# Choosing the 256 best tokens: from blocks of four tiles to a schedule tile by tile

## The chip, the cores and the metric

One kernel runs on one core of a Trainium2 chip. The time is that of the device for one execution, in microseconds, and the median of three executions stands for the kernel.

## What is computed

The program is a chain of four layers over 2048 tokens of width 512, all in float32: a gated linear attention, a layer of 16 experts, a linear attention with a relu feature map, and a layer that works on the 256 best tokens alone. The change touches the seam between the last two. After the third layer each token has `x` (the residual row, 512 wide) and its layer norm, which is the input of the fourth. The part that matters:

```
def _layernorm(x, axis=-1, eps=1e-05):
    m = jnp.mean(x, axis=axis, keepdims=True)
    v = jnp.var(x, axis=axis, keepdims=True)
    return (x - m) / jnp.sqrt(v + eps)
...
scores = jnp.einsum('btd,d->bt', hidden_states, w_router)   # hidden_states is the layer norm of x
_, idx = jax.lax.top_k(scores, k)                           # k = 256 of 2048
idx = jnp.sort(idx, axis=-1)
sel = hidden_states[b, idx]
...
output = hidden_states.at[b, idx].set(gated.reshape(B, k, D))
x = x + output
```

A token is chosen when fewer than 256 tokens stand ahead of it: those with a higher score, and those with the same score and a lower number. The kernel finds that by comparing scores with scores, all against all.

## The kernel before

The tokens are 16 tiles of 128 (`NT`), in 4 blocks of 4 tiles (`NB`, `BT`); a token is a partition. `rows[:, t, :]` holds of tile `t` the residual `x` in columns 0 to 511, its layer norm in 512 to 1023, then the score, then a root mean square. The five engines each run a list written out by hand in the function `linear_attention`; they meet by semaphores alone, and each takes its own list in order.

**The product.** For each tile TensorE multiplies the feature rows `out_t` by the folded matrix `kvo` (L1708: four products, each of which runs as two instructions, so 8 rows a tile in the trace) into one of three PSUM banks, then VectorE adds it to the residual (`residual`, L1753) and takes mean and variance (L1755, L1758). In between TensorE spreads the inverse denominators of the next block (`inverses`, L1682, two on tiles 0 and 2 of each block but the last), and VectorE multiplies them by the features (`quotient`, L1767).

**The scores.** At the end of a block GpSimd computes the inverse deviation of its four tiles (L1598, L1599), VectorE a shift (L1775), ScalarE the four normalised rows (`norm`, L1617), VectorE the dot product of each with the router weights (`score`, L1786), ScalarE a diagonal matrix of each tile's scores (`diagonals`, L1627), and TensorE a product with ones that puts the 128 scores of a tile in a row, the same on each partition (`spread`, L1665). Block n fills PSUM bank n.

**The comparisons.** Once block n is spread, it is compared with every tile `u` up to its end: one instruction compares the scores of tile `u`, a scalar for each partition, with up to 512 spread scores, writes a bfloat16 matrix of ones and zeros and sums its rows into `higher` (VectorE, L1799). Ties within a tile take an instruction of their own (L1811). Twelve of the comparisons are ScalarE's, two instructions each (Sign L1637, Relu L1643). TensorE sums the columns of each matrix (`count`, L1674, one small product for 128 columns), since "u is higher than v" tells of both. All comparisons of the last block, and ScalarE's of the third, come after the last tile's statistics.

**After that.** VectorE adds the parts, compares with 256 (L1838 to L1844), works out the place of each chosen token, and makes for each tile a one-hot matrix of 256 columns (L1857) from which TensorE gathers the token numbers (L1740). The next stage fetches the chosen rows by these numbers from `rows_kept`, a copy in DRAM that SyncE stores block by block (L1568). SyncE's list goes on with the first eight weight chunks of the next stage (L1573), then the rows of the output (L1577) that GpSimd adds up (`bases`, L1592: two SBUF rows, one sum). Each of the two buffers `base` is written again once the DMA of its last content has landed.

## Time and profile before

| | us |
|---|---|
| median of 3 runs | 1142.77 |
| lowest to highest | 1142.71 to 1144.14 |
| the profiled execution | 1138.39 |
| its span in the trace | 1136.6 |
| mean granted clock of TensorE, as a share of full speed | 0.958 |
| TensorE products busy | 1029.5 (91% of the span) |
| VectorE busy | 469.6 (41%) |
| ScalarE busy | 259.5 (23%) |
| GpSimd busy | 186.9 (16%) |

All times in the rows are counted from the span's start. The stage of the change, `linear_attention`, takes the stretch from 776 to 911 us; after it the last layer follows without overlap, since all engines meet at the end of a block of the program. A share over the whole span says little of this stage.

### The profile page before, as it was taken

Reading aid. Unit: us, or ns where it says so; the run is one execution under the profiler, and the core shown is the slowest. Engines: PE = TensorE matmul, PEld = TensorE weight load, DVE = VectorE, ACT = ScalarE, POOL = GpSimd, SP = SyncE. Lnnn points to the kernel's source line nnn. Section 1 sums busy time; section 2 is a strip of 40 time slices with the busy share of each in tenths; the row PEclk is TensorE's granted clock in tenths of the full one; section 3 lists DMA queues with packets and bytes.
Section 4 is the critical chain, followed back from the end, with each engine's and each line's share of the span. In section 5 each row is a group of like instructions: output and inputs, shape, how many; then the busy total and the mean of one; then the engine's idle time right before and its main releaser. Section 6 shows DMA issues by size and latency. Waiting matters only on the chain. (4 is left out here: it accounts for less than half of the span.)

```text
span 1136.6 us, 10816 instructions
## 1 busy us (share of the span) xinstructions
PE 1029.5 (91%) x3920; PEld 603.0 (53%) x3920; DVE 469.6 (41%) x974; ACT 259.5 (23%) x551; POOL 186.9 (16%) x240
## 2 busy tenths in 40 slices
PE   6799899999979999999999999998877469898998
PEld 3444444644467666677534444444323258675775
DVE  5585855556222222221053333104566935772001
ACT  2215243610001121211112111111114422452000
POOL 2212111003700000000035624310024310000000
PEclk9899999999989999999999999999989579998999
DMA  9700000302577666675233202000384534222440
GB/s 356 292 1 0 1 1 0 141 19 84 197 242 227 211 215 216 224 220 174 65 120 112 74 3 72 0 1 28 68 265 111 149 121 145 78 93 75 148 148 18
DMA packets 52997, 133.93 MB, mean 118 GB/s; under 512 B 5280, under 2 KB 21920, under 8 KB 50256
## 3 DMA queue, kind: packets, MB, share of 16 engines
q1 hardware_dynamic: 42784, 106.43, 29.7%
q0 software_dynamic: 5664, 18.35, 4.8%
q10 hardware_dynamic: 4496, 8.46, 1.9%
q8 instruction: 31, 0.51, 0.2%
q14 instruction: 22, 0.18, 0.1%
HBM read 95.20 MB, written 38.29 MB: 117 GB/s over the span
## 5 line engine op out<-in xcount | busy, mean ns | idle before, releaser
L746 PE MATMUL ps<-arena 128*128 128x256 f32 x640 | 142.5, 382 | 9.1 <-DVE arena L1205 9.1
L746 PEld LDWEIGHTS ps<-arena 128*128 128x128 f32 x640 | 122.4, 192 | 33.0 <-issue 16.8
L2105 PE MATMUL ps<-arena,xnt 128*128 128x256 f32 x448 | 102.3, 387 | 4.2 <-DVE arena L2252 2.8
L2105 PEld LDWEIGHTS ps<-arena,xnt 128*128 128x128 f32 x448 | 86.7, 195 | 19.8 <-issue 5.8
L1144 PE MATMUL ps<-arena 128*128 128x512 f32 (+1 forms) x192 | 86.7, 600 | 0.0
L1262 POOL DMA_INDIRECT arena<-expert_out,small x32 | 34.6, 1081 | 270.7 <-DMA expert_out<-arena 261.6
L1708 PE MATMUL ps<-arena 128*128 128x512 f32 x128 | 64.2, 657 | 15.1 <-DVE rows L1753 15.1
L1218 DVE TENSOR_TENSOR arena<-ps,arena 128x256 f32<-128x256 f32 x32 | 13.6, 424 | 138.4 <-ACT arena L1171 138.4
L746 PE MATMUL ps<-xnt,arena 128*128 128x512 f32 x160 | 69.7, 592 | 0.0
L463 PE MATMUL ps<-arena,xnt 128*128 128x512 f32 x128 | 58.3, 600 | 2.1 <-DVE arena L662 1.9
L455 PE MATMUL ps<-arena 128*128 128x512 f32 x128 | 57.3, 595 | 1.0 <-ACT arena L384 1.0
L1391 PE MATMUL ps<-arena,rows 128*128 128x512 f32 x128 | 57.4, 592 | 0.0
L1144 PEld LDWEIGHTS ps<-arena 128*128 128x128 f32 (+1 forms) x192 | 35.2, 189 | 41.5 <-issue 41.5
L1420 PE MATMUL ps<-xnt,arena 128*128 128x512 f32 x128 | 56.9, 592 | 0.0
L1414 PE MATMUL ps<-arena,xnt 128*128 128x512 f32 x128 | 55.6, 592 | 0.0
L1708 PEld LDWEIGHTS ps<-arena 128*128 128x128 f32 x128 | 26.1, 211 | 51.5 <-issue 30.9
L746 PEld LDWEIGHTS ps<-xnt,arena 128*128 128x128 f32 x160 | 30.3, 190 | 37.4 <-issue 37.3
L1455 DVE TENSOR_TENSOR arena<-ps,arena 128x512 f32<-128x512 f32 x16 | 11.1, 691 | 93.5 <-PE ps L1420 93.3
L812 PE MATMUL ps<-arena 128*128 128x512 f32 (+1 forms) x96 | 45.1, 620 | 4.0 <-DVE arena L854 4.0
L463 PEld LDWEIGHTS ps<-arena,xnt 128*128 128x128 f32 x128 | 23.5, 190 | 35.9 <-issue 28.9
L959 POOL DMA_INDIRECT expert_in<-rows,small x32 | 31.4, 980 | 67.9 <-DVEq L1009 58.4
L1420 PEld LDWEIGHTS ps<-xnt,arena 128*128 128x128 f32 x128 | 24.3, 190 | 30.6 <-issue 30.6
(317 smaller groups left out, 1392.1 us busy)
## 6 DMA issues: line engine op xcount, KB each, us to landing
xnt<-in_chunks_dram SPq DMA_DIRECT2D x48, 512.0 KB, 3.4
arena<-in_w_expert_dram SPq DMA_DIRECT2D x16, 1408.0 KB, 6.4
arena<-in_w_expert_dram SPq DMA_DIRECT2D x16, 768.0 KB, 5.2
rows_kept<-rows SPq DMA_DIRECT2D x4, 2052.0 KB, 12.5
expert_in<-arena SPq DMA_DIRECT2D x1, 8192.0 KB, 33.9
arena<-expert_in SPq DMA_DIRECT2D x64, 128.0 KB, 6.4
expert_out<-arena ACTq DMA_DIRECT2D x16, 512.0 KB, 6.5
out_dram<-arena SPq DMA_DIRECT2D x16, 256.0 KB, 2.0
```

The costliest lines, as they stand in the source:

```text
L455: mm = pe.matmul(ps[:, i, :], ot[:, i % 2, j, :], w_og[:, j, :], start=False, stop=(j == KT - 1))
L463: pe.matmul(ps[:, i, :], xnt[n % 2][:, j, i * P:(i + 1) * P], w_ig[:, j, :], start=(j == 0), stop=False)
L746: mm = pe.matmul(out, w[:, j, lo:lo + P], x[:, j, :], start=(j == 0), stop=(j == KT - 1))
L812: mm = pe.matmul(k.ps[:, outer.bank(("down", n, i)), :], k.h_shared[n % 2][0:FROWS[m], m, i * P:(i + 1) * P], down[0:FROWS[m], m, :], star ...
L959: pool.indirect_dma_start(out=k.expert_in[:, :], out_offset=bass.IndirectOffsetOnAxis(ap=k.give[slot][:, t:t + 1], axis=0), in_=rows[:, t, ...
L1144: mm = pe.matmul(ps[:, down_bank[a], :], k.he[p][0:FROWS[m], m, a * P:(a + 1) * P], w[0:FROWS[m], m, :], start=(m == 0), stop=(m == FM - 1))
L1262: pool.indirect_dma_start(out=k.taken[q % 8], out_offset=None, in_=k.expert_out[:, :], in_offset=bass.IndirectOffsetOnAxis(ap=k.take[slot] ...
L1391: mm = pe.matmul(ps[:, j, :], rows[:, t, D + j * P:D + (j + 1) * P], kt[:, t % 2, :], start=(t == 0), stop=(t == NT - 1), skip_group_check ...
L1414: mm = pe.matmul(bank(("Q", n, m)), w_q[:, j, m * P:(m + 1) * P], xnt[n % 2][:, j, :], start=(j == 0), stop=(j == KT - 1))
L1420: mm = pe.matmul(bank(("K", n, i)), xnt[n % 2][:, j, i * P:(i + 1) * P], w_k[:, j, :], start=(j == 0), stop=(j == KT - 1))
L1708: mm = pe.matmul(bank(("out", n, i)), out_t[n % 2][:, m, i * P:(i + 1) * P], kvo[:, m, :], start=(m == 0), stop=(m == KT - 1))
L2105: mm = pe.matmul(bank((what, i))[:, hh * SEL:(hh + 1) * SEL], chunk(what, i)[:, j, hh * P:(hh + 1) * P], ht[:, j, :], start=(j == 0), stop ...
```

## The change

Selection goes tile by tile. The dot product is taken from the raw row `x` right after its statistics, and the score is worked out as (dot product − mean × sum of the weights) × inverse deviation, so it no longer waits for the normalised row. GpSimd computes the deviation of one tile at a time. Each tile is compared with the scores spread before it and its own: for each tile `u` there is one piece for the earlier tiles of its own block ("part"), one for itself ("own", where ties are taken by a mask), one of 512 columns for each full block 1, 2 before it ("bank", VectorE), and one for block 0 (ScalarE, `compare`, for u from 4 to 15, counted by `count_lower` with a factor of −1). Rows are stored by tile, the `slot` row for the one-hot matrices is bfloat16, the small arrays move from `small` to `arena`, `base` gets a place at the end of the arena, and SyncE's wait for the last stores at the end of the stage is dropped.

```
+    one, minus = put(1).bitcast(BF16)[:, 0:1], put(1).bitcast(BF16)[:, 0:1]
+    assert put.at <= k.arena_size - 2 * D
+
+    def banks(u):
+
+        return [("bank", u, b) for b in range(1, u // BT)]
+
+    def near(u):
+
+        return ([("part", u, u // BT)] if u % BT else []) + [("own", u, u // BT)]
+
+    order = []
+    for t in range(NT):
+        order += (near(t - 2) if t >= 2 else []) + (banks(t - 1) if t else [])
+    order += near(NT - 2) + banks(NT - 1) + near(NT - 1)
+    place_of = {piece: q for q, piece in enumerate(order)}
+
+    def columns(piece):
+        what, u, b = piece
+        return {"bank": (b * BW, (b + 1) * BW), "part": (b * BW, u * P), "own": (u * P, (u + 1) * P)}[what]
 
     tasks = []
...
-                sp.wait_ge(s["score_out"], (n + 1) * BT)
-                sp.wait_ge(s["rms_out"], n + 1)
-                sp.dma_start(k.kept.rearrange("(t p) d -> p t d", p=P)[:, n * BT:(n + 1) * BT, :],
-                             rows[:, n * BT:(n + 1) * BT, :]).then_inc(k.rows_stored, 16)
+                for i in range(BT):
+                    t = n * BT + i
+                    sp.wait_ge(s["rms_out"], n + 1)
+                    sp.wait_ge(s["norm_out"], t + 1)
+                    sp.dma_start(k.kept[t * P:(t + 1) * P, :], rows[:, t, :]).then_inc(k.rows_stored, 16)
...
-            for i in range(2):
-                sp.wait_ge(k.base_in[i], 16 * (NT // 2))
...
+            pool.tensor_copy(slot, c(k, "slot")).then_inc(s["slot_out"], 1)
+
+            def base_row(t):
+                pool.wait_ge(s["norm_out"], t + 1)
+                if t >= 2:
+                    pool.wait_ge(k.base_in[t % 2], 16 * (t // 2))
+                pool.tensor_tensor(base[:, t % 2, :], rows[:, t, 0:D], rows[:, t, D:2 * D],
+                                   ALU.add).then_inc(s["base_out"], 1)
...
+            for t in range(NT):
+                n, i = divmod(t, BT)
+                pool.wait_ge(s["ln_stats"], t + 1)
+                pool_done(pool, pool.tensor_scalar(ve[:, t:t + 1], mv[:, t, 1:2], 1.0, 1e-5, ALU.mult, ALU.add))
+                pool.tensor_tensor(rstd[:, t:t + 1], ve[:, t:t + 1], c(k, "neghalf")[:, 0:1],
+                                   ALU.pow).then_inc(s["ln_rstd"], 1)
...
+                if t >= 3:
+                    base_row(t - 3)
+            for t in range(NT - 3, NT):
+                base_row(t)
...
+            def norm(t):
+                act.wait_ge(s["shift_out"], t + 1)
+                act.activation(rows[:, t, D:2 * D], rows[:, t, 0:D], ACT.Identity, bias=shift[:, t:t + 1],
+                               scale=rstd[:, t:t + 1]).then_inc(s["norm_out"], 1)
+
+            def spread_diagonal(t):
+                act.wait_ge(s["score_out"], t + 1)
+                if t >= BT:
+                    act.wait_ge(s["broadcast"], t - BT + 1)
+                act.activation(diagonal[:, t % BT, :], c(k, "ident"), ACT.Copy,
+                               scale=rows[:, t, 2 * D:2 * D + 1]).then_inc(s["diagonal_out"], 1)
+
+            def compare(u):
+
+                q = u - BT
+                act.wait_ge(compared_out["dve"], place_of["own", BT - 1, 0] + 1)
+                if q >= 2:
+                    act.wait_ge(compared_out["act"], q - 1)
+                act.activation(sign[:, q % 2, :].bitcast(BF16), spread_scores[:, 0:BW], ACT.Sign,
+                               bias=rows[:, u, 2 * D:2 * D + 1], scale=-1.0).then_inc(s["sign_out"], 1)
+                act.wait_ge(s["sign_out"], q + 1)
+                if q >= 4:
+                    act.wait_ge(counted["act"], q - 3)
+                act.activation(compared["act"][q % 4], sign[:, q % 2, :].bitcast(BF16), ACT.Relu,
+                               accum_out=lower[:, u:u + 1]).then_inc(compared_out["act"], 1)
...
-            for n in range(NB):
-                norm(n)
-                diagonals(n)
-                if n:
-                    compare(n - 1)
+            act.wait_ge(s["zeroed"], 1)
+            for t in range(NT):
+                spread_diagonal(t)
+                norm(t)
+                if t > BT:
+                    compare(t - 1)
+            compare(NT - 1)
...
+            def spread(t):
+                pe.wait_ge(s["diagonal_out"], t + 1)
+                if t % BT:
+                    pe.wait_ge(compared_out["dve"], place_of["own", t - 1, t // BT] + 1)
+                pe.matmul(ps[:, t // BT, t % BT * P:(t % BT + 1) * P], c(k, "ones"), diagonal[:, t % BT, :], start=True,
+                          stop=True).then_inc(s["broadcast"], 1)
...
+            def count_lower(u):
+                q = u - BT
+                pe.wait_ge(compared_out["act"], q + 1)
+                for t in range(BT):
+                    mm = pe.matmul(ps[:, 4, t:t + 1], compared["act"][q % 4][:, t * P:(t + 1) * P], minus, start=False,
+                                   stop=(u == NT - 1), skip_group_check=True)
+                mm.then_inc(counted["act"], 1)
+
+            def counts(u):
+                for piece in banks(u):
+                    count(piece)
+                if u >= BT:
+                    count_lower(u)
...
+                    t = n * BT + i
+                    if t >= 2:
+                        spread(t - 2)
+                    if t >= 3:
+                        for piece in near(t - 3):
+                            count(piece)
+                    if t >= 2:
+                        counts(t - 2)
+            spread(NT - 2)
+            for piece in near(NT - 3):
+                count(piece)
+            counts(NT - 2)
+            spread(NT - 1)
+            for piece in near(NT - 2):
+                count(piece)
+            counts(NT - 1)
+            for piece in near(NT - 1):
+                count(piece)
...
+                dve.bn_aggr(mv[:, t, :], stats[:, i, :]).then_inc(s["ln_stats"], 1)
+                if t:
+                    dve.wait_ge(s["dot_out"], t)
+                dve.tensor_tensor_reduce(junk, x, router, 1.0, 0.0, ALU.mult, ALU.add,
+                                         dot[:, t:t + 1]).then_inc(s["dot_out"], 1)
...
+            def score(t):
+
+                dve.wait_ge(s["ln_stats"], t + 1)
+                dve.wait_ge(s["dot_out"], t + 1)
+                done(dve.scalar_tensor_tensor(centred[:, t:t + 1], mv[:, t, 0:1], weight_sum, dot[:, t:t + 1], ALU.mult,
+                                              ALU.subtract))
+                dve.wait_ge(s["ln_rstd"], t + 1)
+                dve.scalar_tensor_tensor(rows[:, t, 2 * D:2 * D + 1], centred[:, t:t + 1], -1.0, rstd[:, t:t + 1],
+                                         ALU.mult, ALU.mult).then_inc(s["score_out"], 1)
+                dve.scalar_tensor_tensor(shift[:, t:t + 1], mv[:, t, 0:1], -1.0, rstd[:, t:t + 1], ALU.mult,
                                          ALU.mult).then_inc(s["shift_out"], 1)
...
+                dve.wait_ge(s["score_out"], t + 1)
+
...
+                start, end = columns(piece)
+                own, mine = what == "own", rows[:, u, 2 * D:2 * D + 1]
+                dve.wait_ge(s["broadcast"], (b + 1) * BT if what == "bank" else u + 1)
+                if q >= 8:
+                    dve.wait_ge(counted["dve"], q - 7)
+                    dve.wait_ge(compared_out["dve"], q - 7)
+                out = compared["dve"][q % 8][:, 0:end - start]
+                if own:
+                    ins = dve.scalar_tensor_tensor(out, spread_scores[:, start:end], mine, c(k, "earlier"), ALU.is_ge,
+                                                   ALU.mult, accum_out=higher[:, u, NB:PARTS])
+                else:
+                    part = b if what == "bank" else 0
+                    ins = dve.tensor_scalar(out, spread_scores[:, start:end], mine, 0.0, ALU.is_ge, ALU.add,
+                                            accum_out=higher[:, u, part:part + 1])
+                ins.then_inc(compared_out["dve"], 1)
...
+            done(dve.memset(minus, -1.0))
+            dve.memset(lower, 0.0).then_inc(s["zeroed"], 1)
+            dve.wait_ge(s["zeroed"], 1)
+            number_of = c(k, "number")
+            done(dve.scalar_tensor_tensor(after, number_of[:, 1:2 * NT:2], 1.0 * P, number_of[:, 0:2 * NT:2], ALU.mult, ALU.add))
+            done(dve.tensor_scalar(after[:, 0:BT], after[:, 0:BT], -1.0, T - 1.0 - (NT - BT) * P, ALU.mult, ALU.add))
+            done(dve.tensor_scalar(after[:, BT:NT], after[:, BT:NT], -1.0, T - 1.0 + BW, ALU.mult, ALU.add))
+            dve.wait_ge(s["router_in"], 16)
+            done(dve.tensor_reduce(weight_sum, router, AX.X, ALU.add))
+            for m in range(KT):
+                quotient(0, m)
+            for t in range(NT):
+                n, i = divmod(t, BT)
+                residual(n, i)
+                if n + 1 < NB and i % 2 == 0:
+                    quotient(n + 1, i)
+                    quotient(n + 1, i + 1)
+                if t:
+                    score(t - 1)
+                if t >= 2:
+                    for piece in near(t - 2):
+                        compare(piece)
+                if t:
+                    for piece in banks(t - 1):
+                        compare(piece)
+            score(NT - 1)
+            for piece in near(NT - 2) + banks(NT - 1) + near(NT - 1):
+                compare(piece)
...
-                dve.tensor_scalar(onehot[t % 4], c(k, "slot"), place[:, t:t + 1], None,
+                dve.tensor_scalar(onehot[t % 4], slot, place[:, t:t + 1], None,
                                   ALU.is_equal).then_inc(s["onehot_out"], 1)
```

TensorE's list, from the product of tile 3's neighbour onward in the kernel before: L1708 are products of tiles (x4 is one tile), L1682 inverses, L1665 spreads, L1674 counts.

```order
L1708 MATMUL ps<-arena 128x512 x4
L1665 MATMUL ps<-arena,con 128x128 x4
L1708 MATMUL ps<-arena 128x512 x4
L1682 MATMUL ps<-arena 128x512 x2
L1708 MATMUL ps<-arena 128x512 x8
L1682 MATMUL ps<-arena 128x512 x2
L1708 MATMUL ps<-arena 128x512 x4
L1665 MATMUL ps<-arena,con 128x128 x4
L1674 MATMUL ps<-arena 128x1 x6
L1708 MATMUL ps<-arena 128x512 x16
```

And in the changed kernel, from the product of tile 6: L1721 are now the products of tiles, L1695 inverses, L1662 a spread, L1673 counts of VectorE's pieces, L1681 counts of ScalarE's.

```order
L1721 MATMUL ps<-arena 128x512 x4
L1695 MATMUL ps<-arena 128x512 x2
L1662 MATMUL ps<-arena,con 128x128
L1673 MATMUL ps<-arena 128x1 x4
L1681 MATMUL ps<-arena 128x1 x4
L1721 MATMUL ps<-arena 128x512 x4
L1662 MATMUL ps<-arena,con 128x128
L1673 MATMUL ps<-arena 128x1
L1681 MATMUL ps<-arena 128x1 x4
L1721 MATMUL ps<-arena 128x512 x4
```

Spreads and counts have moved from the end of a block to behind each tile's product, and each tile from 6 on has a group of L1681 ahead of the next tile's product.

ScalarE's list in the kernel before, from the diagonals of block 1 (L1627 are diagonals, L1617 normalised rows, L1637 and L1643 a comparison):

```order
L1617 ACTIVATE rows<-rows,small 128x512 x4
L1627 ACTIVATE arena<-con,rows 128x128 x4
L1637 ACTIVATE arena<-ps,rows 128x512
L1643 ACTIVATE arena,small<-arena 128x512
L1637 ACTIVATE arena<-ps,rows 128x512
L1643 ACTIVATE arena,small<-arena 128x512
```

And in the changed kernel, from the diagonal of tile 3 (L1625 diagonal, L1618 normalised row, L1634 and L1639 a comparison):

```order
L1625 ACTIVATE arena<-con,rows 128x128
L1618 ACTIVATE rows<-rows,arena 128x512
L1625 ACTIVATE arena<-con,rows 128x128
L1618 ACTIVATE rows<-rows,arena 128x512
L1625 ACTIVATE arena<-con,rows 128x128
L1618 ACTIVATE rows<-rows,arena 128x512
L1634 ACTIVATE arena<-ps,rows 128x512
L1639 ACTIVATE arena<-arena 128x512
```

The first comparison, of tile 4, now stands behind the diagonal and the normalised row of tile 5, and so on: the comparison of tile u stands behind both of tile u + 1.

## Rows read from the trace of the kernel before

**Rows 1.** Stretches of the timeline: busy time by engine, granted clock, DMA share, GB/s.

```profile
868.00:888.00 20.00, 9.99 (x51) 6.05 (x51) 15.42 (x39) 9.72 (x20) 8.91 (x11) 0.72 0.66 162
888.00:908.00 20.00, 7.57 (x109) 5.55 (x109) 17.95 (x68) 10.48 (x24) 4.36 (x4) 0.50 0.70 167
```

**Rows 2.** Timeline of TensorE, products of the stage: start, length, line, count, idle before.

```profile
794.69 7.13 PE L1708 MATMUL ps<-arena 128*128 128x512 f32 x16
801.76 1.13 PE L1682 MATMUL ps<-arena 32*128 32x512 f32 x4
...
814.67 8.83 PE L1708 MATMUL ps<-arena 128*128 128x512 f32 x16 [3.66 <-DVE rows L1753]
...
841.83 9.22 PE L1708 MATMUL ps<-arena 128*128 128x512 f32 x16 [8.26 <-DVE rows L1753]
...
870.33 5.19 PE L1708 MATMUL ps<-arena 128*128 128x512 f32 x8 [3.17 <-DVE rows L1753]
```

**Rows 3.** Timeline of VectorE: residual adds, statistics and quotients.

```profile
798.43 0.69 DVE L1753 TENSOR_TENSOR rows<-ps,rows 128x512 f32<-128x512 f32 x1 [1.64 <-PE ps L1708]
...
799.89 0.18 DVE L1758 BATCH_NORM_AGGREGATE small<-small 128x2 f32<-128x6 f32 x1
...
803.42 1.50 DVE L1767 TENSOR_TENSOR arena<-ps,arena 128x512 f32<-128x512 f32 x2
...
820.11 0.69 DVE L1753 TENSOR_TENSOR rows<-ps,rows 128x512 f32<-128x512 f32 x1 [3.05 <-PE ps L1708]
...
847.65 0.69 DVE L1753 TENSOR_TENSOR rows<-ps,rows 128x512 f32<-128x512 f32 x1 [3.44 <-PE ps L1708]
...
875.56 0.69 DVE L1753 TENSOR_TENSOR rows<-ps,rows 128x512 f32<-128x512 f32 x1 [1.30 <-PE ps L1708]
```

**Rows 4.** Timeline of VectorE and GpSimd: two dot products, GpSimd beside them.

```profile
832.31 0.69 DVE L1786 CUSTOM_DVE_ANT_0 arena<-rows,arena 128x512 f32<-128x512 f32 x1 [0.88 <-ACT rows L1617]
833.15 1.79 DVE L1786 CUSTOM_DVE_ANT_0 arena<-rows,arena 128x512 f32<-128x512 f32 x1
...
833.13 2.94 POOL L1592 TENSOR_TENSOR arena<-rows 128x512 f32<-128x512 f32 x2
```

**Rows 5.** Timeline of ScalarE: normalised rows, a diagonal, one comparison.

```profile
859.02 2.93 ACT L1617 ACTIVATE rows<-rows,small 128x512 f32<-128x512 f32 x4 [21.12 <-DVE small L1775]
861.86 0.39 ACT L1627 ACTIVATE arena<-con,rows 128x128 f32<-128x128 f32 x1
...
869.53 0.69 ACT L1637 ACTIVATE arena<-ps,rows 128x512 bf16<-128x512 f32 x1 [3.12 <-DVEq L1807]
870.25 0.63 ACT L1643 ACTIVATE arena<-arena 128x512 bf16<-128x512 bf16 x1
870.79 0.19 ACT L1643 ACTIVATION_READ_ACCUMULATOR arena<-arena 128x1 f32 x1
```

**Rows 6.** Timeline of VectorE: comparisons of the last block.

```profile
897.93 0.75 DVE L1799 TENSOR_SCALAR_CACHE_REDUCE arena<-ps,rows 128x512 bf16<-128x512 f32 x1
...
898.60 0.35 DVE L1811 SCALAR_TENSOR_TENSOR arena<-ps,rows,con 128x128 f32<-128x128 f32 x1
...
898.99 0.62 DVE L1799 TENSOR_SCALAR_CACHE_REDUCE arena<-ps,rows 128x384 bf16<-128x384 f32 x1
```

**Rows 7.** Timelines of VectorE, GpSimd, TensorE: threshold and one-hot rows.

```profile
901.99 1.17 DVE L1844 TENSOR_SCALAR small<-small 128x16 f32<-128x16 f32 x1
...
905.48 4.29 DVE L1857 TENSOR_SCALAR arena<-con,small 128x256 bf16<-128x256 f32 x16
...
900.64 2.48 POOL L1592 TENSOR_TENSOR arena<-rows 128x512 f32<-128x512 f32 x2 [10.15 <-DMA out_dram<-arena]
...
905.98 4.06 PE L1740 MATMUL ps<-arena 128*128 128x2 bf16 x32 [1.67 <-DVE arena L1857]
```

**Rows 8.** DMA queue of SyncE, and the issues with median us to landing.

```profile
814.47 6.71 SPq L1573 DMA_DIRECT2D xnt<-in_chunks_dram  x8
...
xnt<-in_chunks_dram SPq DMA_DIRECT2D x9, 512.0 KB, 13.9
```

More of the change, by code:

```diff
@@ L1508, in linear_attention @@
     tiny = Place(k.small, 0, k.token_at)
-    stats, mv, rstd, ve, shift = tiny(BT, 6), tiny(BT, 2), tiny(BT), tiny(BT), tiny(BT)
-    mean_square = tiny(BT)
     chosen, total, place, past = tiny(NT), tiny(NT), tiny(NT), tiny(NT)
-    found = tiny(ST)
+    found, weight_sum = tiny(ST), tiny(1)
     PARTS = NB + 1
-    one, tied = put(1).bitcast(BF16)[:, 0:1], put(P)
-    on_scalar = (0, BT, 2 * BT, 0)
-    def comparisons(n):
-        return ([("act" if u < on_scalar[n] else "dve", u, n * BW, (n + 1) * BW, False) for u in range(n * BT)] +
-                [("dve", u, u * P, (n + 1) * BW, True) for u in range(n * BT, (n + 1) * BT - 1)])
-    def numbered(n, engine):
-        before = sum(which == engine for i in range(n) for which, *_ in comparisons(i))
-        mine = [rest for which, *rest in comparisons(n) if which == engine]
-        return [(before + j, *rest) for j, rest in enumerate(mine)]
-    def all_of(engine):
-        return sum(which == engine for n in range(NB) for which, *_ in comparisons(n))
-    higher, ahead = tiny(NT, PARTS), tiny(NT)
+    stats, mv, rstd, ve, shift = put(BT, 6), put(NT, 2), put(NT), put(NT), put(NT)
+    mean_square, dot, centred = put(BT), put(NT), put(NT)
+    higher, lower, ahead, after = put(NT, PARTS), put(NT), put(NT), put(NT)
+    one, minus = put(1).bitcast(BF16)[:, 0:1], put(1).bitcast(BF16)[:, 0:1]
[12 more added lines that the diff above has]
+        return {"bank": (b * BW, (b + 1) * BW), "part": (b * BW, u * P), "own": (u * P, (u + 1) * P)}[what]
     tasks = []
@@ L1668, in count @@
-            def count(engine, q, u, start, end, own):
-                pe.wait_ge(compared_out[engine], q + 1)
-                which = compared[engine][q % len(compared[engine])]
-                for t in range(start // P + own, end // P):
-                    at = t * P - start
-                    mm = pe.matmul(ps[:, 4, t:t + 1], which[:, at:at + P], one, start=(u == 0 and t == 1),
-                                   stop=(u == t - 1), skip_group_check=True)
-                mm.then_inc(counted[engine], 1)
+            def spread(t):
[4 more added lines that the diff above has]
+                          stop=True).then_inc(s["broadcast"], 1)
@@ new lines, in count @@
+            def count(piece):
+                q = place_of[piece]
+                _, u, _ = piece
+                start, end = columns(piece)
+                pe.wait_ge(compared_out["dve"], q + 1)
+                for t in range(start // P, end // P):
+                    at = t * P - start
+                    mm = pe.matmul(ps[:, 4, t:t + 1], compared["dve"][q % 8][:, at:at + P], one, start=(q == 0),
+                                   stop=(u == NT - 1), skip_group_check=True)
+                mm.then_inc(counted["dve"], 1)
@@ new lines, in compare @@
+            def compare(piece):
+                q = place_of[piece]
+                what, u, b = piece
+                start, end = columns(piece)
+                own, mine = what == "own", rows[:, u, 2 * D:2 * D + 1]
[12 more added lines that the diff above has]
+                ins.then_inc(compared_out["dve"], 1)
```

154 lines of the change are left out of this document (22 added, 132 removed).

## The prediction

> **What bounds the stage now.** Over the whole span TensorE is busy, but the change lives in one stage, so I read the stretches first. From 868 to 888 us TensorE is busy for 9.99 of 20 us, from 888 to 908 for 7.57 at a granted clock of 0.50, while VectorE works 15.42 and then 17.95 us [rows 1]. The end of the stage is VectorE's. The timeline of TensorE then shows where the products stand: two tiles in 7.13 us when nothing holds them, and waits of 3.66, 8.26 and 3.17 us at the block borders, each ended by VectorE [rows 2]. After each of these waits the granted clock is low and the next tile is slow. The residual add of a tile starts 3.74 us after its product when the clock is high (794.69 to 798.43), and 5.44, 5.82 and 5.23 us after it at those borders [rows 2, 3]; I take 5.5. The last residual add starts at 875.56 [rows 3] and the decision ends at 901.99 + 1.17 = 903.16 [rows 7]: a tail of 27.6 us. That tail and the three border waits are what a schedule by tiles can give back.
>
> **The first six tiles.** Before the first product VectorE gets two more fills, three tiny operations and a sum over 512 columns; the wait for the quotients hides a part, so +0.5. Tile 1's product then starts at 795.2. Two tiles take 7.13, two inverses 1.13 [rows 2], a spread about 0.2, tile 3 takes 3.57, a spread and counts 0.4: tile 4 starts at about 807.6, where it started at 814.67. Its quotients are ready, for VectorE no longer stops for four scores. Tile 4 with inverses, a spread and counts: 5.1. Tile 5 with the same less inverses, and half a us of waiting: 4.5. Tile 6 starts at 817.3. VectorE's work in an even tile is 2.26 (residual to end of dot product) + 1.75 (two quotients) + 0.5 (score) + 0.3 to 0.8 (pieces), so it keeps up.
>
> **The loop from tile 6 on.** Here TensorE's new list matters more than the amount of work. Behind the product of tile t it counts ScalarE's comparison of tile t−2. On ScalarE that comparison stands behind the diagonal and the normalised row of tile t−1. Those need the score and shift of t−1, which VectorE computes only after the residual, dot product and quotients of tile t, and these need the product of tile t itself. Queued behind the waiting count is the product of tile t+1. So product, VectorE, ScalarE and TensorE follow one another in each tile, and nothing overlaps. From product start to product start:
> - product to residual add: 5.5 (3.74 at the high clock) [rows 2, 3]. TensorE idles about 5 us a tile here, more than at the border with 3.17, after which it was slow, so I take the slow value.
> - residual and statistics to the dot product's start: 1.46 to the aggregation and 0.10 behind it [rows 3]. Dot product 0.70 (0.69 [rows 4]). Then the centred value with its wait 0.21 and the score 0.17, estimates after the aggregation, the smallest operation in the rows, with 0.18 [rows 3]. Together 2.64.
> - two quotients, 1.75, in tiles 6, 8 and 10 only (1.50 busy and a short wait [rows 3]).
> - ScalarE: diagonal 0.3 to the next start, normalised row 0.72 (four in 2.93), Sign 0.72 from start to the next start, Relu and accumulator 0.73 (870.25 to 870.98) [rows 5]. With the signal, 2.5.
> - TensorE: four small counts and the release, 0.35, an estimate below four times 0.13, the pace of the small products at the low clock (32 in 4.06 [rows 7]), and above nothing.
> - VectorE's own pieces of the tile (0.3 to 0.9, and 0.67 for each bank, from 897.93 to 898.60 [rows 6]) lie beside ScalarE's 2.5 and the next product: nothing.
>
> That is 11.0 us a tile. One cost is unknown: GpSimd's inverse deviation and its sum for `base` now run beside the score's small operations. The row shows what such a meeting costs: a dot product that began with GpSimd's sum took 1.79 us where the one before took 0.69 [rows 4], and the comparison with 256 took 1.17 beside two such sums [rows 7]. Below, nothing is hit; above, the sum's whole 1.26 us per tile. The first, short tile-wise operations are likely hit in part only, so I take 0.5 a tile. The Trainium skill says of this (GPSIMD Engine Reference, Key points) that GpSimd shares its SBUF interfaces with VectorE and contends with instructions in a two-port mode or with two SBUF inputs. By that rule score and shift, with two SBUF inputs each, could be held for the whole sum, and the time would be that of the heavy rival below; by the row, the quotients with an input in PSUM escape, and so may the rest.
>
> Nine cycles lead from tile 6 to tile 15: 9 × 11.5 = 103.5, less 1.8 since tile 6 itself is still fast, plus 3 × 1.75: 107.0. The product of tile 15 starts at 924.3, its residual add at 929.8.
>
> **The tail.** Counted from that add: score 14 at 2.6, ScalarE until 5.1, VectorE with pieces of tiles 13 and 14 and score 15 until 5.1; diagonal 15, row 15 and comparison 14 until 7.6; TensorE counts that, and only then spreads tile 15, at 8.3; own pieces of tile 15 (0.54 and 0.27) until 9.3; sums and comparison with 256 about 1.3, and 1.0 for GpSimd's last sums, which stood in the old tail too [rows 7]. 11.6 in place of 27.6. The decision falls at 941.4, 38.2 later than at 903.16.
>
> **Edits beside the loop.** GpSimd's third `base` sum waits for the landing of the first, which SyncE issues behind eight weight chunks: 6.71 us of issue, 13.9 us to landing [rows 8]. SyncE comes to them near 817 instead of 814, so that sum runs at 832 to 837. GpSimd's next deviation is wanted at 836, so the cost is 0 to 3; I take 1. Storing by rows adds 12 issues of at most 0.84 us (6.71 for eight [rows 8]) on a queue that mostly waits, and the last store lands while TensorE still counts: nothing. The dropped wait of SyncE ended before the others met: nothing. The bf16 `slot`: the sixteen comparisons take 4.29 us and TensorE's 32 gathers behind them 4.06 [rows 7], so with a faster VectorE the gathers remain: −0.3 at most. The Trainium skill (VectorE: DVE Perf Modes, The perf-mode tier table) has tensor_scalar four times as fast on bf16 in SBUF as in the basic mode. By that, 16 × (0.27 − 0.07) = 3.2 us would go on VectorE, an estimate, of which TensorE's row lets 0.3 through.
>
> **Sum.** 38.2 + 1 − 0.3 = 39 us. The profiled execution of 1138.39 becomes 1177.3; the median of the runs stands 4.4 above it, so 1142.8 + 39 = **1181.8 us**.
>
> **The rivals.**
> - *The same loop, high clock.* If TensorE's granted clock stays high through the idle 5 us, each of nine products costs 1.76 less: −15.8, 1166 us. For it: the small spreads and counts break the idle time. Against: it was low after each border wait, and 0.50 from 888 to 908 with small products all along [rows 1].
> - *The same loop, heavier.* The clock never rises within a tile (product 7.3 instead of 5.5: +16), or GpSimd holds the score for its whole sum (+0.76 a tile, +7): 1189 to 1205 us.
> - *The count doesn't hold TensorE (faster).* If ScalarE's comparison were done when TensorE comes to it, tiles would be bound by VectorE: 2.26 + 0.5 + 0.7 + 1.3 = 4.9 us with quotients averaged in. Then 9 × 4.9 + 3.74 + 11.6 puts the decision at 876.7, 26.5 earlier: 1117 us. It decides from a cycle of about 7.7 us: (903.2 + 0.3 − 11.6 − 5.5 − 817.3) / 9. For it: the border waits and the old tail are real. Against: the lists leave no room, and each link has a row; 7.7 is under the sum of the links even at the high clock (9.2).
> - *No change:* the cycle would have to fall on 7.7 by chance, or the score to be off the path.
>
> **How the numbers follow.** Forecast 0.70, with its own range 1170 to 1194 (contention 0 to 1, products 5.2 to 5.8). High clock 0.12, heavier 0.09, faster 0.08, no change 0.01. The range of 1160 to 1202 takes in the high clock and most of the heavy case and leaves about 0.15 out, more of it below. A measurement of this kernel can tell about 0.2%, 2.3 us. Faster 0.08, same 0.01, slower 0.91.
>
> **What would show it.** In the chain of waits, TensorE L1681 waits for ScalarE L1639 ten times in the loop, some 5 us each; ScalarE L1625 waits for VectorE L1793. Products of tiles 7 to 15 start 11 to 13 us apart, 2 us more at 7, 9 and 11. The granted clock from 830 to 930 is near 0.6. The decision ends near 941, 11 to 12 us behind the last residual add. GpSimd's third sum waits over 10 us for a store. I am wrong if the products stand 5 us apart, if TensorE's waits for ScalarE are short, or if VectorE is busy for 90% of the loop.

## The result

The changed kernel takes 1185.4 us (median of 4 runs, 1183.62 to 1188.24), the kernel before 1142.8 us (also 4 runs, 1142.71 to 1144.14): a ratio of 1.0375, with a 95% interval of 1.0353 to 1.0398. The forecast was 1181.8 us, range 1160 to 1202. The profiled execution took 1183.62 us with a span of 1181.8, where it was 1138.39 and 1136.6 before: 45.2 us more.

First the chain of events at the place where the prediction put the loss. The waits of the stage, 776 to 960 us of the changed kernel: engine and line, what ended the wait, us in total, times, longest.

```profile
ACT arena L1625 <- DVE rows L1793: 122.8, 16, 18.7
...
DVE rows L1767 <- PE ps L1721: 72.1, 14, 8.8
...
PE ps L1681 <- ACT arena L1639: 57.1, 12, 8.9
...
POOL arena L1592 <- DMA out_dram<-arena: 27.8, 2, 18.1
...
DVE rows L1793 <- POOL arena L1599: 3.1, 1, 3.1
```

Each engine of the loop waits for the next one: ScalarE for the score, VectorE for the product, TensorE for ScalarE's comparison. TensorE's border waits of [rows 2] (15.1 us in three) gave way to 57.1 us in twelve. Where three engines wait for each other in a ring, none is the bound; the ring is. One turn of it, on all engines, from the residual add behind one product to the residual add behind the next:

```profile
864.65 0.69 DVE L1767 TENSOR_TENSOR rows<-ps,rows 128x512 f32<-128x512 f32 x1 [7.91 <-PE ps L1721]
...
866.11 0.18 DVE L1770 BATCH_NORM_AGGREGATE arena<-arena 128x2 f32<-128x6 f32 x1
866.21 0.66 DVE L1773 CUSTOM_DVE_ANT_0 arena<-rows,arena 128x512 f32<-128x512 f32 x1
866.38 0.54 POOL L1598 TENSOR_SCALAR arena<-arena 128x1 f32<-128x1 f32 x1 [10.67 <-DVE arena L1770]
...
867.04 0.16 DVE L1793 SCALAR_TENSOR_TENSOR rows<-arena 128x1 f32<-128x1 f32 x1
...
867.24 0.40 ACT L1625 ACTIVATE arena<-con,rows 128x128 f32<-128x128 f32 x1 [8.82 <-DVE rows L1793]
...
867.52 1.26 POOL L1592 TENSOR_TENSOR arena<-rows 128x512 f32<-128x512 f32 x1
867.54 0.80 ACT L1618 ACTIVATE rows<-rows,arena 128x512 f32<-128x512 f32 x1
...
868.95 0.63 ACT L1639 ACTIVATE arena<-arena 128x512 bf16<-128x512 bf16 x1
869.48 0.19 ACT L1639 ACTIVATION_READ_ACCUMULATOR arena<-arena 128x1 f32 x1
869.72 0.25 PE L1681 MATMUL ps<-arena 128*128 128x1 bf16 x4 [4.83 <-ACT arena L1639]
...
869.84 5.38 PE L1721 MATMUL ps<-arena 128*128 128x512 f32 x8
...
875.25 0.69 DVE L1767 TENSOR_TENSOR rows<-ps,rows 128x512 f32<-128x512 f32 x1 [6.44 <-PE ps L1721]
```

From the residual add (864.65) to the score's end (867.20) 2.55, to the end of ScalarE's accumulator (869.67) 2.47 more, to the next product 0.17: 5.19 us, where the forecast's terms were 2.64 + 2.5 + 0.35 = 5.49. The other half is the product itself, 5.41 from its start to the add at 875.25, as after the old borders [rows 2, 3]. The counts and products on TensorE from tile 7 to tile 15:

```profile
830.26 0.27 PE L1681 MATMUL ps<-arena 128*128 128x1 bf16 x4 [5.37 <-ACT arena L1639]
830.39 6.46 PE L1721 MATMUL ps<-arena 128*128 128x512 f32 x8
845.98 0.27 PE L1681 MATMUL ps<-arena 128*128 128x1 bf16 x4 [8.89 <-ACT arena L1639]
846.11 5.44 PE L1721 MATMUL ps<-arena 128*128 128x512 f32 x8
...
914.96 5.15 PE L1721 MATMUL ps<-arena 128*128 128x512 f32 x8
...
925.34 5.08 PE L1721 MATMUL ps<-arena 128*128 128x512 f32 x8
```

Products start 10.4 to 12.5 us apart, with one step of 15.72. TensorE stands idle for 35 to 48% of such a stretch, and its granted clock there lies between its two levels of 0.5 and 1.0, as the windows show (us, busy time of PE, PEld, DVE, ACT, POOL, then the clock, DMA share and GB/s):

```profile
848.00:868.00 20.00, 11.47 (x32) 4.93 (x30) 7.86 (x25) 3.16 (x7) 3.85 (x6) 0.79 0.38 115
868.00:888.00 20.00, 13.01 (x38) 5.67 (x39) 5.70 (x18) 4.04 (x9) 3.11 (x4) 0.74 0.07 26
888.00:908.00 20.00, 10.46 (x37) 5.08 (x36) 7.70 (x28) 4.80 (x10) 6.26 (x10) 0.74 0.41 132
```

In [rows 1] VectorE was busy for 15.4 and 18.0 of 20 us of such stretches; now it is for 5.7 and 7.7. These stretches are no longer the stage's end but the middle of the loop. The end did shrink, as the change intended: from the last residual add to the decision it was 27.6 us [rows 3, 7] and is 12.75 now. The ring costs more than that saved.

The end of the stage, VectorE and GpSimd. Decision (L1863) and one-hot rows (L1877), to be held against [rows 7]:

```profile
935.28 1.24 DVE L1790 SCALAR_TENSOR_TENSOR arena<-arena,small 128x1 f32<-128x1 f32 x1
936.56 1.19 DVE L1793 SCALAR_TENSOR_TENSOR rows<-arena 128x1 f32<-128x1 f32 x1
...
943.04 0.17 DVE L1863 TENSOR_SCALAR small<-arena 128x16 f32<-128x16 f32 x1
...
945.54 5.39 DVE L1877 TENSOR_SCALAR arena<-arena,small 128x256 bf16<-128x256 bf16 x16
...
935.25 2.49 POOL L1592 TENSOR_TENSOR arena<-rows 128x512 f32<-128x512 f32 x2
947.41 2.64 POOL L1592 TENSOR_TENSOR arena<-rows 128x512 f32<-128x512 f32 x2 [9.68 <-DMA out_dram<-arena]
```

The decision ends at 943.21, 40.05 later than before. The one-hots took 5.39 us and not 4.29. The 45.2 us of the two profiled executions are therefore 40.05 to the decision, 1.1 in the one-hots, 1.75 in the last layer's gather of rows (10.70 from the cast of the token numbers to VectorE's first row, 8.96 before), and 2.3 behind it.

### The profile page after: what moved, and what is told of

Its sections match the earlier page's. It is cut to its first block and busy times, and to the rows that moved or that the text cites. A ratio compares the mean times of both kernels' runs of the same rounds, so it can differ in the third digit from the quotient of the medians.

```text
span 1181.8 us, 10994 instructions
## 1 busy us (share of the span) xinstructions
PE 1047.6 (89%) x3936; PEld 611.6 (52%) x3936; DVE 467.9 (40%) x1017; ACT 259.6 (22%) x551; POOL 198.2 (17%) x265
## 5 line engine op out<-in xcount | busy, mean ns | idle before, releaser
L746 PEld LDWEIGHTS ps<-arena 128*128 128x128 f32 x640 | 122.4, 192 | 33.0 <-issue 16.8
L1721 PE MATMUL ps<-arena 128*128 128x512 f32 x128 | 78.2, 769 | 0.0
L455 PE MATMUL ps<-arena 128*128 128x512 f32 x128 | 57.3, 596 | 1.0 <-ACT arena L384 1.0
L1681 PE MATMUL ps<-arena 128*128 128x1 bf16 x48 | 3.2, 170 | 57.1 <-ACT arena L1639 57.1
L1721 PEld LDWEIGHTS ps<-arena 128*128 128x128 f32 x128 | 30.8, 252 | 37.6 <-issue 36.3
L746 PEld LDWEIGHTS ps<-xnt,arena 128*128 128x128 f32 x160 | 30.3, 190 | 37.4 <-issue 37.3
```

What stands on the lines that cost most here:

```text
L455: mm = pe.matmul(ps[:, i, :], ot[:, i % 2, j, :], w_og[:, j, :], start=False, stop=(j == KT - 1))
L746: mm = pe.matmul(out, w[:, j, lo:lo + P], x[:, j, :], start=(j == 0), stop=(j == KT - 1))
L1721: mm = pe.matmul(bank(("out", n, i)), out_t[n % 2][:, m, i * P:(i + 1) * P], kvo[:, m, :], start=(m == 0), stop=(m == KT - 1))
```

## The experiments

Ratios are to the kernel before on the same chip, whose medians there were 1142.1 (first four kernels), 1140.8 (next four) and 1141.1 us (last two). Edits are against the changed kernel where nothing else is said; an added or removed line shifts later line numbers by one to four.

**1. TensorE counts ScalarE's comparison one tile later.** (e1_count_late) Nothing else moves; tile 15's comparison is counted on its own behind the last pieces.

```diff
-                if u >= BT:
-                    count_lower(u)
+                if u > BT:
+                    count_lower(u - 1)
...
             counts(NT - 1)
+            count_lower(NT - 1)
```

> The changed kernel with one thing moved: TensorE counts ScalarE's comparison of tile t-3 behind the product of tile t, not that of t-2. Theory of the closed loop: the wait of TensorE for ScalarE (57 us in 12 waits) goes, tiles stand about 5 us apart, bound by VectorE. But GpSimd's third sum still waits for a store behind the eight weight chunks until about 840 us, so the score of tile 6 comes no earlier than 843, and eight tiles at 5 and a tail of 9 follow: decision near 893 instead of 943, time 1130 to 1142 us. Rival, the cost lies in the finer work itself (more small operations on VectorE and GpSimd, slow clock): no change, 1182 to 1189 us.

Measured: 1132.7 us, ratio 0.9917 (0.9885 to 0.9950). The wait of TensorE for ScalarE is nearly gone:

```profile
PE ps L1681 <- ACT arena L1639: 5.9, 6, 1.5
```

One position in TensorE's list is worth 53 us. That settles the ring as the cause, against every account by amount of work.

**2. ScalarE compares tile t in turn t.** (e2_compare_now) The slack of one tile is given on the other engine.

```diff
-                if t > BT:
-                    compare(t - 1)
-            compare(NT - 1)
+                if t >= BT:
+                    compare(t)
```

> The changed kernel with ScalarE's list alone altered: the comparison of tile t stands right behind its own diagonal and row, not behind those of tile t+1. Theory of the closed loop: the same link is cut from the other side, so the same time as when TensorE counts a tile later, 1130 to 1142 us, within 3 us of each other. Rival, finer work or clock as the cause: 1182 to 1189 us.

Measured: 1131.3 us, 0.9907 (0.9878 to 0.9936), within 1.4 us of experiment 1. The timeline of TensorE, tiles 6 to 10:

```profile
818.90 3.68 PE L1720 MATMUL ps<-arena 128*128 128x512 f32 x8
824.10 3.68 PE L1720 MATMUL ps<-arena 128*128 128x512 f32 x8
829.62 3.68 PE L1720 MATMUL ps<-arena 128*128 128x512 f32 x8
846.23 5.30 PE L1720 MATMUL ps<-arena 128*128 128x512 f32 x8
851.76 3.68 PE L1720 MATMUL ps<-arena 128*128 128x512 f32 x8
```

Apart from one step, products now stand 5.2 to 5.5 us apart here, near the 4.9 of the rival in which VectorE bounds a tile. The one step of 16.6 us is a wait that the ring had partly hidden. VectorE's score of tile 6 and GpSimd's waits there:

```profile
842.45 1.13 DVE L1792 SCALAR_TENSOR_TENSOR rows<-arena 128x1 f32<-128x1 f32 x1 [12.28 <-POOL arena L1599]
```

GpSimd could not start its third base sum until 840.17, since it waited 18.98 us for base stores that SyncE had issued behind the chunks. Experiments 5 to 8 follow this wait.

**3. TensorE kept busy through its wait** (e3_filler): ten small products into unused columns ahead of the count. They add nothing to any result that is read.

```diff
             def count_lower(u):
                 q = u - BT
+                if u < NT - 2:
+                    for _ in range(10):
+                        pe.matmul(ps[:, 4, 256:512], c(k, "ident"), k.con[:, 0:256], start=False, stop=False,
+                                  skip_group_check=True)
                 pe.wait_ge(compared_out["act"], q + 1)
```

> The changed kernel with ten added products of 256 columns of constants (about 4.3 us at the high clock, results unused) ahead of each of ten waits of TensorE for ScalarE, in time in which it stands idle. The loop stays closed. Theory that the slow clock adds 1.7 us to each of nine or ten products: the granted clock stays high, a product reaches VectorE after 3.7 instead of 5.0 to 6.5 us, tiles stand 9.3 (11.1 with quotients) apart: 15 to 18 us less, 1167 to 1171 us. If the clock were not the reason for the long products: 1185 us or more, since the filler can only delay.

Measured: 1169.8 us, 1.0231 (1.0202 to 1.0261). TensorE at tiles 13 and 14, and a window:

```profile
900.22 3.68 PE L1725 MATMUL ps<-arena 128*128 128x512 f32 x8
...
904.13 4.56 PE L1681 MATMUL ps<-con 128*128 128x256 f32 x20
909.00 0.25 PE L1685 MATMUL ps<-arena 128*128 128x1 bf16 x4 [0.31 <-ACT arena L1639]
909.12 3.68 PE L1725 MATMUL ps<-arena 128*128 128x512 f32 x8
```

```profile
888.00:908.00 20.00, 19.31 (x93) 13.47 (x92) 9.87 (x38) 6.29 (x13) 8.38 (x13) 1.00 0.45 133
```

The ring is closed as before, but at a granted clock of 1.00 the product takes 3.68 us, 3.71 to the residual add, and a turn without quotients 8.90. The links are those of before (8.90 − 3.71 = 5.19); against the 5.41 of the turn shown above the slow clock costs 1.7 us, against the mean of all nine, 5.65, it costs 1.9, and work thrown away makes the kernel 15.6 us faster. It also gives the price of the rival with a high clock: 1169.8, worked out ahead as 1166.

**4. A link taken out of the ring** (e4_row_behind): ScalarE compares tile t−1 before it makes the normalised row of tile t.

```diff
                 spread_diagonal(t)
-                norm(t)
                 if t > BT:
                     compare(t - 1)
+                norm(t)
```

> The changed kernel with ScalarE's normalised row of tile t put behind the comparison of tile t-1, not ahead of it. The loop stays closed but loses one link of 0.71 us. Theory of the closed loop: 0.7 us less in each of ten cycles and one or two in the tail, 7 to 9 us less, 1176 to 1179 us. Rival, a wait elsewhere (GpSimd's deviation, the stores) sets the pitch: no change, 1184 to 1187 us.

Measured: 1180.9 us, 1.0344 (1.0320 to 1.0369), 4.5 us below the changed kernel. The two intervals overlap, so the rows have to carry this one. In the turn at 864 the path from the residual add to the count fell from 5.07 to 4.36 (863.97 to 868.33), which is 0.71, or 6.4 us over nine tiles. From tile 6 to tile 15 it took 101.2 us, not 105.7, so 1.9 of it was lost again. In the turn from tile 7 to 8 the score waits 4.12 us for GpSimd's third sum where it had waited 3.07: the freed link went into that wait, 1.1 us. The products of tiles 7 to 14 took 46.5 us from start to residual add, against 45.7. I had expected 1176 to 1179 and counted on the links alone; that range was missed.

**5. Base stores ahead of the chunks** (e5b_after_stores_first, e5_stores_first), once on the changed kernel (first) and once on the kernel of experiment 2 (second).

```diff
-                if n == 0:
-                    sp.wait_ge(s["kvo_out"], KT)
-                    for i in range(SLOTS):
-                        sp.dma_start(k.xnt[:, i * CH:(i + 1) * CH], io["chunks"][i]).then_inc(k.chunk_in[i], 16)
                 for i in range(BT):
                     t = n * BT + i
                     sp.wait_ge(s["base_out"], t + 1)
                     sp.dma_start(io["out"][t * P:(t + 1) * P, :], base[:, t % 2, :]).then_inc(k.base_in[t % 2], 16)
+                if n == 0:
+                    sp.wait_ge(s["kvo_out"], KT)
+                    for i in range(SLOTS):
+                        sp.dma_start(k.xnt[:, i * CH:(i + 1) * CH], io["chunks"][i]).then_inc(k.chunk_in[i], 16)
```

> The changed kernel with this one edit: SyncE issues the base stores of block 0 ahead of the eight weight chunks. Theory: of the step of 15.72 us between the products of tiles 7 and 8, some 4 us are the score of tile 6 behind GpSimd's third base sum; the pitch falls to 11 to 12 us, the score's wait of 3.1 us for GpSimd goes, and the time is 3 to 5 us less than the changed kernel's 1185.4: 1180 to 1183 us, a ratio of 1.033 to 1.036 to before. All other pitches stay at 10.4 to 12.5 us. Rival: the pitch is long because of TensorE's clock there; then nothing changes, 1184 to 1187 us.

Measured: 1179.6 us, 1.0345 (1.0300 to 1.0391). The wait of the score for GpSimd is gone and the step from tile 7 to 8 is 11.24 us (828.16 to 839.40), not 15.72; tile 6 to 15 takes 101.3 and not 105.7. The medians differ by 5.8, a little more than the 3 to 5 expected. Of the 6.5 us between the two profiled executions 2.2 had come before the product of tile 6 (817.42 and not 819.66), which the edit does not touch; 4.3 are left for it.

> The kernel e2_compare_now, in which besides SyncE issues the base stores of block 0 ahead of the eight weight chunks. Theory: in e2 the score of tile 6 waited 12.28 us for GpSimd, which sat in the third base sum until base stores that SyncE had issued behind the chunks had landed (it waited 18.98 us). With the stores first that wait is under 3 us, the products of tiles 7 and 8 stand 5.3 to 6 us apart like the others, and the time is some 11 us less than e2's: 1118 to 1122 us against a kernel before of 1142. Rival: the stores are slow because they share the DMA engines with the row stores of the block, and not because of the chunks ahead of them; then the third sum still waits over 10 us, and the time is 1128 to 1132 us.

Measured: 1129.8 us, 0.9905 (0.9867 to 0.9942), against 1131.3, no difference that these runs can tell. The theory missed; the rival has the time right and its reason wrong, for the third sum no longer waits over 10 us. The waits of this kernel:

```profile
POOL arena L1592 <- DMA out_dram<-arena: 34.4, 4, 14.9
...
DVE rows L1792 <- POOL arena L1599: 6.8, 1, 6.8
```

GpSimd's timeline tells where they went: the third sum waits 5.95 us now, the seventh 14.87.

```profile
829.35 1.28 POOL L1592 TENSOR_TENSOR arena<-rows 128x512 f32<-128x512 f32 x1 [5.95 <-DMA out_dram<-arena]
...
858.47 1.26 POOL L1592 TENSOR_TENSOR arena<-rows 128x512 f32<-128x512 f32 x1 [14.87 <-DMA out_dram<-arena]
```

The chunks now stood ahead of block 1's stores, on which the seventh sum waits. On the slower ring of the changed kernel that block came too late to meet them, on this one it did not.

**6. The chunks ahead of all row stores** (e8_chunks_first), on the kernel of experiment 2, with SyncE's wait for the kvo rows in front. The same lines go from behind block 0's row stores.

```diff
+            sp.wait_ge(s["kvo_out"], KT)
+            for i in range(SLOTS):
+                sp.dma_start(k.xnt[:, i * CH:(i + 1) * CH], io["chunks"][i]).then_inc(k.chunk_in[i], 16)
             for n in range(NB):
```

> The kernel e2_compare_now, in which besides SyncE issues the eight weight chunks as soon as the kvo rows are built (near 786 us of the span) and not behind block 0's row stores. Theory: e5 moved the chunks behind the base stores of block 0, and the wait of the scores for GpSimd did not go: it went from tile 6 (12.3 us) to tile 10 (6.8 us), since 4 MB of chunks shared the DMA engines with the row and base stores of the next block. In e2 the DMA engines move almost nothing from 780 to 813 us. With the chunks there, no store of the selection stage meets them: the third base sum waits under 7 us, no score waits over 2 us for GpSimd, and the time is 9 to 12 us less than e2's: 1119 to 1122 us. Rival: the stores of rows and base sums alone fill the queue, and a wait of 5 us or more stays in block 1; then 1124 to 1130 us.

Measured: 1120.9 us, 0.9816 (0.9787 to 0.9845), 10.4 below the kernel of experiment 2, as the theory had it. SyncE's queue has the chunks 33 us earlier than in the kernel of experiment 2 (819.17), and the longest wait of a sum inside the loop is 5.81:

```profile
785.65 3.72 SPq L1569 DMA_DIRECT2D xnt<-in_chunks_dram  x8
```

```profile
828.39 1.27 POOL L1591 TENSOR_TENSOR arena<-rows 128x512 f32<-128x512 f32 x1 [5.81 <-DMA out_dram<-arena]
```

No wait of the score for GpSimd is left in the waits of the stage. So it was the chunks ahead of the stores, and there was room for them before. Whether the stores stood behind them in the queue or shared the DMA engines with them, these runs do not part.

**7. Four buffers for base sums** (e9_four_base_buffers), on the kernel of experiment 6, with `t % 4` and `t // 4` at the sum, the store and the waits for it.

```diff
-    base = Place(k.arena, k.arena_size - 2 * D, k.arena_size)(2, D)
+    base = Place(k.arena, k.arena_size - 4 * D, k.arena_size)(4, D)
```

> e8_chunks_first with four buffers of base sums in place of two, so that a sum waits for the store of four sums before. Theory: GpSimd's waits for base stores (37.5 us in e2, of which 10.0 at the stage's end) fall under 10 us in all, the last sums end before the one-hots begin, and the last layer's gather of rows meets less of the stores: 1 to 4 us less than e8, 1116 to 1120 us. Rival: the gather is late because the row stores and the last base stores share the DMA engines whenever they are issued; then the time is e8's within 1 us.

Measured: 1117.3 us, 0.9783 (0.9753 to 0.9812). GpSimd's last four sums now run in one go, end before the one-hots begin and wait for no store.

```profile
874.51 4.99 POOL L1591 TENSOR_TENSOR arena<-rows 128x512 f32<-128x512 f32 x4
```

This is the fastest version: 23.8 us below the kernel before, 68 below the changed one, with the work of the change unaltered.

**8. The one-hots** (e6_slot_f32, e7_before_slot_bf16): the changed kernel with the f32 constant instead of the bf16 slot, and the kernel before with the slot. The edit of the first, which the second makes the other way round:

```diff
-                dve.tensor_scalar(onehot[t % 4], slot, place[:, t:t + 1], None,
+                dve.tensor_scalar(onehot[t % 4], c(k, "slot"), place[:, t:t + 1], None,
```

> The changed kernel with this one edit: the one-hot rows are again made from the f32 constant and not from the bf16 slot. For its rows, not its time. Theory: in the changed kernel the 16 one-hots took 5.39 us with two holes of about 1.06 us beside GpSimd's last two base sums, since the bf16 form, and only it, is held while GpSimd's sum runs; with f32 they take 4.3 us as before with sums beside them, and the stage ends 1 us earlier. Rival: any VectorE work is held beside those sums, and f32 takes 6 us or more.

> The kernel before with this part of the change alone: the bf16 slot, from which the one-hot rows are made. Theory: where no base sum of GpSimd runs beside them (in the kernel before the last sums start at 900.64 and end at 903.1, the one-hots start at 905.48) they take 3.2 us and not 4.29, as in e2_compare_now, and TensorE's 32 gathers 3.06 and not 4.06 us; the time falls by 1 us, 1141 to 1142 against 1142.1, which the measurement hardly tells from nothing. What I had forecast, 0.3 us at most, is the rival: TensorE's gathers stay near 4 us.

Measured: 1183.3 us, 1.0367 (1.0317 to 1.0418), and 1143.5 us, 1.0019 (0.9996 to 1.0043). As times these say nothing. As rows they do. The first two are VectorE and GpSimd of the changed kernel with the f32 constant, the last two VectorE and TensorE of the kernel before with the slot:

```profile
945.96 6.30 DVE L1877 TENSOR_SCALAR arena<-con,small 128x256 bf16<-128x256 f32 x16
...
947.71 2.56 POOL L1592 TENSOR_TENSOR arena<-rows 128x512 f32<-128x512 f32 x2 [9.56 <-DMA out_dram<-arena]
```

```profile
909.03 3.23 DVE L1860 TENSOR_SCALAR arena<-arena,small 128x256 bf16<-128x256 bf16 x16
...
909.47 3.06 PE L1742 MATMUL ps<-arena 128*128 128x2 bf16 x32 [1.60 <-DVE arena L1860]
```

Without GpSimd's sums beside them the sixteen take 4.29 in f32 [rows 7] and 3.23 in bf16; beside two sums 6.30 and 5.39. The slot gains about 1 us in either place, and the sums cost 2.0 to 2.2 in either form. My theory, that only the bf16 form is held, was wrong; the rival was right.

## Why the prediction held, and where its terms were off

**The mechanism held.** TensorE's count of ScalarE's comparison waits for the score of the tile whose product has just ended. TensorE waits for ScalarE twelve times, nine of them ahead of the products of tiles 7 to 15, at 4.6 to 5.4 us with one of 8.9. Moving that count alone by one tile gives 0.9917 in place of 1.0375.

**The first six tiles** were 2.4 us too short: tile 6's product started at 819.66 and not at 817.3. The term of +0.5 for VectorE's extras is not to blame. From the start of the reciprocal (L1824 at 782.58, before L1820 at 781.86) to the first quotient (787.80, before 786.50) it is 5.22 us now and was 4.64, so they cost 0.6. The reciprocal itself started 0.7 later, by the stage's start and the landing of a load, and the last two inverses and the first product took 1.5 longer, at a granted clock of 0.59 (788.6 to 796.4) and not 0.73 (787.3 to 793.6). That differs from one execution to the next: in the first kernel of experiment 5, whose lists are the same up to there, tile 1's product started at 795.25 and tile 6's at 817.42, where the forecast had 795.2 and 817.3.

**The loop** was 107.0 us by the sum, plus 1 for the chunk stall. It took 105.68 with the stall in it: 49.5 for the products of tiles 6 to 14 from start to residual add, 46.7 for nine times the 5.19 of the turn above (the sum had 5.49), 5.5 for three pairs of quotients (1.8 each), and 4.0 for the stall. The term of 0.5 us a tile for GpSimd beside the score was nothing: GpSimd's sum stands behind its deviation, the score is released by the same deviation, and is over (867.20) when the sum starts (867.52). Where sums stood ahead, they did meet: 1.13 us for the score of tile 6 (842.32), 1.24 and 1.19 at 935.28 and 936.56. There the trace agrees with the rule on shared SBUF interfaces in the Trainium skill (GPSIMD Engine Reference, Key points), which I had put against the heavier case; in the ordinary turn the two never overlap. The value taken for the product behind a wait, 5.5, stood against 5.12 to 6.51, mean 5.65. The granted clock from 830 to 930 was 0.75, not near 0.6 as forecast.

**The chunk stall** was mis-sized: 4.0 in place of 1, above the bound of 0 to 3. I had put the third sum at 832 to 837; it ran at 840.04, and a fourth followed behind one deviation at 842.18. The score waited 3.07 for the deviation and then took 1.13 beside the fourth sum, not 0.16:

```profile
840.04 1.26 POOL L1592 TENSOR_TENSOR arena<-rows 128x512 f32<-128x512 f32 x1 [18.10 <-DMA out_dram<-arena]
...
842.18 1.26 POOL L1592 TENSOR_TENSOR arena<-rows 128x512 f32<-128x512 f32 x1
...
842.32 1.13 DVE L1793 SCALAR_TENSOR_TENSOR rows<-arena 128x1 f32<-128x1 f32 x1 [3.07 <-POOL arena L1599]
```

**The tail** took 12.75 us from the last residual add (930.46) to the decision, not 11.6. GpSimd's sums at 935.25 added 2.0 to two operations of 0.2, against the 1.0 that the sum had.

**The bf16 slot** was forecast at −0.3 because TensorE's 4.06 us for its gathers were taken for its own pace. They were VectorE's: with the slot and nothing beside it TensorE took 3.06. The gain is 1.06. By the table of the Trainium skill (VectorE: DVE Perf Modes, The perf-mode tier table) I had worked out 3.2 us on VectorE. That working was itself wrong, for the same table of the Trainium skill has f32 in SBUF at twice the basic mode, which leaves half of 4.29, 2.1 us, as the estimate. The rows give 4.29 − 3.23 = 1.06, half of that, and they decide. The gain was outweighed in the changed kernel by the last base sums, which before ended ahead of the one-hots [rows 7] and now start among them: +1.1 in all.

**Behind the stage** I had counted nothing. The gather of rows landed 1.75 us later. In the changed kernel the row stores were done by then: from 947 to 949 the DMA engines were busy for 2% of the time, and the gather was issued from 953.16 on. With four buffers, where no sum comes late, it was 10.7 too, so the sums and their late stores are not the cause. In experiment 3, which has the rows by tiles, two late stores and the same loads behind them, it was 9.4, so neither are these by themselves. The cause stays open. So do the last 2.3 us: from the gather's landing to the end it was 216.9 before and 219.2 after, and in the ten others it lies between 216.6 and 220.2 in no order that I can read; the kernel before with nothing but the slot has 218.2.

The parts add up on the profiled executions to 45.2, against a forecast of 39: +0.85 to the decision beyond the 38.2 and 1, +1.4 in the one-hots, +4.05 behind. That the decision came within 0.85 is in part luck: the first six tiles (+2.4), the loop with its stall (−2.3), the last product (−0.4) and the tail (+1.15) cancel, and within the loop the stall (+3.0) and longer products (+1.8) stand against the contention that never came (−4.5) and shorter links (−2.7). The median came closer than the sum of parts, 3.6 us off, because before's profiled execution lay 4.4 us below its median and after's 1.8: that part is chance.

## What to carry to other kernels

When work is cut into finer pieces, write down for each in-order engine what stands directly ahead of the next long operation, and follow the releasers once round: if they come back to the same engine's last long operation, the turn is the sum of all links however idle each engine is, and one place of slack in any one list (a count of the tile before, a comparison made in its own turn) opens it. Repair one wait at a time and read the waits again, since here a queue of transfers cost 4 us in the ring and 10 once it was open. Loads that are needed much later belong where the DMA engines stand idle, and the transfers of a later stage should be looked for behind whatever is moved.

## What the runs showed of the hardware

- An idle TensorE costs more than its idle time: the same product took 3.68 us at a granted clock of 1.00 and 5.1 to 6.5 where TensorE had waited some 5 us before each, with 0.61 to 0.83 over 20 us. Throwaway products in the wait made the kernel 1.3% faster.
- VectorE and GpSimd hold each other in both directions. VectorE's score took 1.13 us beside a GpSimd sum (842.32) and 0.16 without one (867.04). GpSimd's deviation step on 128x1 took 0.54 us when it started 0.17 after VectorE's dot product (866.38), and 0.19 when VectorE stood idle:

```profile
841.39 0.19 POOL L1598 TENSOR_SCALAR arena<-arena 128x1 f32<-128x1 f32 x1
```

- Sixteen one-hots on VectorE were held 2.0 to 2.2 us by two GpSimd sums of 1.3 us each, in f32 and in bf16 alike.
